# Second attention of a two-layer block: value products issued in halves over two steps, and one head in four takes its distance factor on GpSimd

**Profiler page.** The page is one execution under the profiler, slowest core; times in us unless marked ns, Lnnn a source line. Parts: engine busy times, 40 slices in busy tenths (PEclk is TensorE's granted clock), DMA queues, the critical chain, the costliest instruction groups (busy, mean ns, idle before and its releaser), DMA issues. The chain is left out here.

```text
span 1003.6 us, 23815 instructions
## 1 busy us (share of the span) xinstructions
PE 817.1 (81%) x9569; PEld 564.8 (56%) x9569; DVE 577.3 (58%) x1334; ACT 431.6 (43%) x833; POOL 177.0 (18%) x195
## 2 busy tenths in 40 slices
PE   1788877988736999989968799999999964499970
PEld 1677777877733777779936533333333323377750
DVE  5364454544565664567636687777777515543326
ACT  1232332322335664334445726666666642233321
POOL 1100000000101552000024300000000000577750
PEclk7789989999986999979977959999999985599995
DMA  7000000000003001400020000000000005211114
GB/s 184 14 2 3 3 3 2 3 3 3 3 2 105 2 1 36 139 16 1 0 64 1 6 1 3 3 2 3 2 3 3 3 1 154 80 47 48 47 39 118
DMA packets 39898, 28.83 MB, mean 29 GB/s; under 512 B 11190, under 2 KB 38170, under 8 KB 39574
## 3 DMA queue, kind: packets, MB, share of 16 engines
q1 hardware_dynamic: 33760, 21.53, 7.6%
q0 software_dynamic: 2496, 4.66, 1.7%
q10 hardware_dynamic: 3542, 1.22, 0.5%
HBM read 22.93 MB, written 4.65 MB: 27 GB/s over the span
## 5 line engine op out<-in xcount | busy, mean ns | idle before, releaser
L1256 DVE TENSOR_REDUCE a_negmax<-a_rowscores 128x1 f32<-128x512 f32 x256 | 160.8, 683 | 44.4 <-PE a_rowscores L1183 44.3
L1291 ACT ACTIVATE a_probs<-a_scoresT 128x1024 f32<-128x1024 f32 x128 | 130.8, 1023 | 71.5 <-PE a_scoresT L1203 71.5
L382 PE MATMUL a_proj<-xT,w_qkv 128*64 128x128 f32 x1536 | 101.2, 288 | 2.8 <-PEq L256 1.2
L382 PEld LDWEIGHTS a_proj<-xT,w_qkv 128*64 128x64 f32 x1536 | 89.1, 145 | 10.9 <-issue 6.3
L1183 PE MATMUL a_rowscores<-ksT,qsT 24*128 24x512 f32 x256 | 91.3, 527 | 2.7 <-DVE a_negmax L1256 1.1
L1203 PE MATMUL a_scoresT<-bias,fold 96*32 96x512 bf16 x1024 | 80.5, 392 | 0.0
L486 ACT ACTIVATE a_v<-a_proj,bqkv 128x128 f32<-128x128 f32 x128 | 36.6, 373 | 76.1 <-PE a_proj L382 76.1
L1214 PE MATMUL a_outT<-a_probs,a_vz 128*32 128x512 f32 x512 | 67.0, 600 | 0.3 <-ACT a_probs L1291 0.3
L1194 PE MATMUL a_scoresT<-qsT,ksT 26*128 26x512 f32 x256 | 65.3, 505 | 0.0
L1194 PEld LDWEIGHTS a_scoresT<-qsT,ksT 26*128 26x128 f32 x256 | 24.2, 186 | 63.9 <-issue 57.7
L505 POOL TENSOR_TENSOR a_probs<-a_probs,a_rsum 128x512 f32<-128x512 f32 x16 | 16.7, 1048 | 223.9 <-DVE a_rsum L446 223.9
(11 more groups left out here) (253 smaller groups left out, 1610.3 us busy)
## 6 DMA issues: line engine op xcount, KB each, us to landing
wg<-in_L_ffn_Wg_dram SPq DMA_DIRECT2D x16, 128.0 KB, 2.1
wu<-in_L_ffn_Wu_dram SPq DMA_DIRECT2D x16, 128.0 KB, 2.1
wd<-in_L_ffn_Wd_dram SPq DMA_DIRECT2D x16, 128.0 KB, 2.3
e_y<-y_rows SPq DMA_DIRECT2D x8, 256.0 KB, 4.9
w_qkv<-in_L_attn_w_qkv_dram SPq DMA_DIRECT2D x12, 128.0 KB, 5.1
bias<-in_att_bias_dram SPq DMA_DIRECT2D x1, 1536.0 KB, 8.8
e_wgu<-in_L_ffn_w_gate_dram SPq DMA_DIRECT2D x8, 176.0 KB, 3.0
e_wgu<-in_L_ffn_w_up_dram SPq DMA_DIRECT2D x8, 176.0 KB, 3.1
```

The costliest lines, as they stand in the source:

```text
L382: last = nc.tensor.matmul(PJ[f % 2][half * HD0:(half + 1) * HD0, j, :], w[:, c, k // 3 * 4 + j, :], xT[:, t0:t0 + P], start=True, stop=True)
L1256: nc.vector.tensor_reduce(neg[:, n % 2, w // 2, h:h + 1], slot("max", i)[:, :], AX.X, ALU.max, negate=True).then_inc(release("max", i), 1)
L1291: nc.scalar.activation(PR[:, J % 2, 2 * p:2 * p + 2, :], S2[U % 2][:, :, :], ACT.Exp).then_inc(s_e, 1)
```

**Timings so far.**

| what | value |
| --- | --- |
| time, median of 3 runs | 1005.56 us (1002.39 to 1006.93) |
| profiled execution, its own time | 1005.39 us |
| span of its profile | 1003.6 us |
| busy over the span: TensorE / VectorE / ScalarE / GpSimd | 817.1 / 577.3 / 431.6 / 177.0 us |
| second attention, from the first row maximum to the start of the last value product | 574.7 to 816.4 us |
| granted TensorE clock, 613 to 818 us | 1.00 |
| TensorE busy, 613 to 640 us | 27.00 of 27.00 us |

**Reference program.**

```python
def _L1_attn_ref(x, Wq, bq, Wkv_down, bkv_down, Wkv_up, bkv_up, Wo, bo):
    ...
    att = jnp.einsum('bhqd,bhkd->bhqk', q, k) / jnp.sqrt(jnp.float32(HEAD_DIM))
    idx = jnp.arange(Tn, dtype=jnp.float32)
    dist_signed = idx[:, None] - idx[None, :]
    log_sparse = -0.1 * jnp.log(jnp.abs(dist_signed) + 1.0)
    decay = jnp.exp(-jnp.maximum(dist_signed, 0.0) * 0.01)
    att = att + (log_sparse + jnp.log(decay + 1e-09))[None, None]
    att = jax.nn.softmax(att, axis=-1)
    out = jnp.einsum('bhqk,bhkd->bhqd', att, v)
    ...
    out = out + 0.2 * infini_out
    out = out.transpose(0, 2, 1, 3).reshape(Bn, Tn, D_MODEL)
    return out @ Wo + bo
```

**Change tried.** Four things change together.

- The distance term of the fourth head of each group is no longer added by TensorE. Its score matmul ends the sum, so the odd step of each pair has four distance matmuls and not eight. Instead, after the exponential, GpSimd multiplies this head's 128 x 512 probabilities in place by a table of the exponentials of the distance term (`near`, one more input of 1 MB, 128 x 4 x 512 f32). This is `closer`, once a pair.
- The value products of a pair, which stood in one step at full width (512 queries), are split by columns: the first half in the odd step, the second in the even step after it. Where the key block is the first of its group (j = 0) they stay whole and stand in the even step. They wait for the second exponential of their pair, and for GpSimd's product.
- The probabilities have three buffers and not two, and the exponential waits for value products three pairs back.
- GpSimd's list is put in the order copy of the values of group n, then products of group n - 1, and the copy of the group's output by ScalarE stands one step later. Two semaphores of the offsets become one.

```diff
         VZ = ph.sb("vz", [P, 2, NB, HG, RS])
-        PR = ph.sb("probs", [P, 2, HG, T])
+        PR = ph.sb("probs", [P, 3, HG, T])
         neg = ph.sb("negmax", [P, 2, NB, HG])
...
                 nc.tensor.matmul(S2[U % 2][:, h % 2, :], ksT[rows, g, b * T + j * P:b * T + (j + 1) * P],
-                                 qsT[rows, g, b * T:(b + 1) * T], start=True, stop=False)
+                                 qsT[rows, g, b * T:(b + 1) * T], start=True, stop=(h == HG - 1))

...
             if U == 0:
-                pe.wait_ge(s_c, 32)
+                pe.wait_ge(s_c, 48)
             j = U % 8 // 2
-            for i in range(2):
+            for i in range(2 - U % 2):
                 for c in range(4):
...

-        def pv(pe, J):
+        def pv_done(J):
+
+            return 7 * (J // NB) + 2 * (J % NB) + 1
+
+        def pv(pe, J, half):
             n, j = divmod(J, NB)
-            pe.wait_ge(s_e, 2 * J + 2)
+            cols = slice(half * T // 2, (half + 1) * T // 2) if j else slice(0, T)
+            if half == 0 or j == 0:
+                pe.wait_ge(s_e, 2 * J + 2)
+                pe.wait_ge(s_near, J + 1)
             if j == 0:
...
             for h in range(HG):
-                last = nc.tensor.matmul(OB[h * RS:(h + 1) * RS, :], VZ[:, n % 2, j, h, :], PR[:, J % 2, h, :],
-                                        start=(j == 0), stop=(j == NB - 1))
+                last = nc.tensor.matmul(OB[h * RS:(h + 1) * RS, cols], VZ[:, n % 2, j, h, :], PR[:, J % 3, h, cols],
+                                        start=(j == 0), stop=(j == NB - 1 and half == 1))
             last.then_inc(s_pv, 1)
...
         def turn_offsets(pe, n):
-            pe.wait_ge(s_lo, n + 1)
+            pe.wait_ge(s_lo, 2 * n + 2)
             slot_free(pe, "offsets", n)
...
-                wait(v, s_lo, n - 1)
+                wait(v, s_lo, 2 * (n - 1))
...
-                                    ALU.bitwise_and).then_inc(s_hi, 1)
-            v.wait_ge(s_hi, n + 1)
+                                    ALU.bitwise_and).then_inc(s_lo, 1)
+            v.wait_ge(s_lo, 2 * n + 1)
...
             if p == 0:
-                wait(a, s_pv, J - 1)
-            nc.scalar.activation(PR[:, J % 2, 2 * p:2 * p + 2, :], S2[U % 2][:, :, :], ACT.Exp).then_inc(s_e, 1)
+                wait(a, s_pv, pv_done(J - 3))
+            nc.scalar.activation(PR[:, J % 3, 2 * p:2 * p + 2, :], S2[U % 2][:, :, :], ACT.Exp).then_inc(s_e, 1)

...
         def o_out(a, n):
-            a.wait_ge(s_pv, NB * (n + 1))
+            a.wait_ge(s_pv, pv_done(NB * n + NB - 1))
             wait(a, s_ot, n - 1)
...
                         distances(pe, U)
-                    if U % 2 and 0 <= (U - 3) // 2 < NU1 // 2:
-                        if U == 3:
-                            pe.wait_ge(s_z, 2)
-                        pv(pe, (U - 3) // 2)
+                    if U == 3:
+                        pe.wait_ge(s_z, 2)
+                    J, half = (U - 3) // 2, (U - 3) % 2
+                    if 0 <= J < NU1 // 2 and (J % NB or half):
+                        pv(pe, J, half)
                     for kind, n in extras(U):
...
                         exps(a, U)
-                    if U % 8 == 1 and 0 <= (U - 9) // 8 < NG1:
-                        o_out(a, (U - 9) // 8)
+                    if U % 8 == 2 and 0 <= (U - 10) // 8 < NG1:
+                        o_out(a, (U - 10) // 8)
                     for kind, n in extras(U):
...
                 g.wait_ge(s_z, 2)
+                def closer(g, J):
+                    g.wait_ge(s_e, 2 * J + 2)
+                    p3 = PR[:, J % 3, HG - 1, :]
+                    nc.gpsimd.tensor_tensor(p3, p3, near[:, J % NB, :], ALU.mult).then_inc(s_near, 1)
+
+                g.wait_ge(s_c, 48)
                 for n in range(NG1):
                     b, gr = n // G1, n % G1
-                    wait(g, s_pv, NB * (n - 1))
+                    wait(g, s_pv, pv_done(NB * (n - 1) - 1))
                     src = vN[:, b * NB:(b + 1) * NB, gr * HG * HD1:(gr + 1) * HG * HD1].rearrange("p n (h d) -> p n h d", h=HG)
                     nc.gpsimd.tensor_copy(VZ[:, n % 2, :, :, 0:HD1], src).then_inc(s_vz, 1)
-                    if n % G1 == 1 and n > G1:
-                        remember(g, n // G1 - 1)
+                    if n == 0:
+                        continue
+                    for J in range(NB * (n - 1), NB * n):
+                        closer(g, J)
+                        if J == NB * (n - 1) + 1 and n % G1 == 1 and n > G1:
+                            remember(g, n // G1 - 1)
+                for J in range(NU1 // 2 - NB, NU1 // 2):
+                    closer(g, J)
                 remember(g, B - 1)
...
+            near = sb3("near", [P, NB, T])
...
+                sp.dma_start(near[:, :, :], a["att_near"]).then_inc(s_bias, 16)
...
-                       digits[:, :].bitcast(BF16).rearrange("p (k q) -> p k q", q=T), a["L1_attn_Wo"], a["L1_attn_bo"], s_bias)
+                       digits[:, :].bitcast(BF16).rearrange("p (k q) -> p k q", q=T), near, a["L1_attn_Wo"], a["L1_attn_bo"], s_bias)
...
+        "att_near": by_block(np.exp(np.ascontiguousarray(bias.T).astype(np.float64)).astype(f)),
```

More of the change, by code:

```diff
@@ L1109, with attention1 @@
 PIECES = 3
-def attention1(nc, x_nat, xT, qsT, ksT, vN, inf, ident, fold, bias, Wo, bo_in, s_c):
+def attention1(nc, x_nat, xT, qsT, ksT, vN, inf, ident, fold, bias, near, Wo, bo_in, s_c):
     NG1 = B * G1
@@ L1134, in attention1 @@
         s_wo, s_z, s_vz, s_xb = (ph.sem(n) for n in ("wout", "zeros", "v_in", "x_and_bias"))
-        s_S1, s_mx, s_hi, s_lo, s_mt, s_mo, s_m = (ph.sem(n) for n in (
-            "rowscored", "maxed", "offset_high", "offset_rest", "offsets_turned", "offsets_out", "offsets_in"))
-        s_S2, s_e, s_pv, s_o = (ph.sem(n) for n in ("scored", "exped", "pv", "o_out"))
+        s_S1, s_lo, s_mt, s_m = (ph.sem(n) for n in (
+            "rowscored", "offsets_split", "offsets_turned", "offsets_in"))
+        s_S2, s_e, s_near, s_pv, s_o = (ph.sem(n) for n in ("scored", "exped", "distanced", "pv", "o_out"))
         s_ot, s_rc, s_mem, s_nt, s_y = (ph.sem(n) for n in ("o_turned", "recip", "memory", "back", "y_"))
```

**After the run.** The edit cost 0.92% of the run time.

The changed kernel took 1015.02 us (median of 13 runs, 1007.32 to 1018.96) against 1004.84 us before (13 runs); the ratio is 1.0092, with a 95% interval of 1.0064 to 1.012. The profiled execution took 1018.7 us, its span is 1016.9 us; it lies at the slow end of its runs, and its granted TensorE clock, 0.876 on average, is the lowest of the 13.

What follows compares the result with a forecast made beforehand. TensorE carries the chain and VectorE limits the gain: 0.22 + 0.25 - 0.08 = about 0.39 us a pair, 25 us over 64 pairs, about 22 after new waits. Predicted 983.5 us, between 974 and 998.

Steps and rivals of the forecast that it cites:

- Four distance matmuls fewer and value products in halves save about 0.39 us a pair: Second attention, TensorE, steady pair of steps: 0.22 + 0.25 - 0.08 = about 0.39 us saved a pair.
- value products in halves: Second attention, TensorE: three of four value products issued twice at half width, charged 0.1 us each, 0.08 in the net.
- less of distances: TensorE in the second attention: four of 16 distance matmuls a pair removed, half of 0.44, saving 0.22 us.
- waiting row scores: Row scores wait 0.30 us a pair for a buffer VectorE still reads; spreading value products saves most, 0.25 us.
- Times 64 pairs: Second attention: the net saving of about 0.39 us a pair taken over 64 pairs gives 25 us.
- all new waits: VectorE, busy 2.5 us a pair besides offsets and divisions, close to 2.73 left: saving cut from 25 to about 22 us.
- GpSimd's product is ready in time: Product after a pair's second exponential, needed about 1.4 us later; the like-sized addition takes 1276 ns, so just fits.
- The danger that the forecast named: GpSimd's multiply takes some 2 us beside VectorE; value products wait 0.7 us a pair, 45 us, about 1028 us; slower 0.07.

**Why the prediction was wrong.**

The forecast was 983.5 us, 22 less than before; the kernel got 0.9% slower, 1015.02 us against 1004.84.

**What caused the loss.** Once a group VectorE masks the offsets (the negated row maxima), a short instruction that reads and writes SBUF, and TensorE waits to transpose the result. This mask was held while GpSimd multiplied. In the changed kernel it took 1.07 us on average from 613 to 780 us, against 0.18 before, and it ended 0.03 to 0.04 us after GpSimd's product in all 14 groups where one was running; the two masks that met no product took 0.18 us, the later of them at 598.00 us:

```profile
598.00 0.17 DVE L1270 TENSOR_SCALAR a_offsets<-a_negmax 128x16 int32<-128x16 int32 x1
...
612.72 1.26 POOL L1397 TENSOR_TENSOR a_probs<-a_probs,near 128x512 f32<-128x512 f32 x1
...
612.91 1.10 DVE L1270 TENSOR_SCALAR a_offsets<-a_negmax 128x16 int32<-128x16 int32 x1 [0.20 <-DVE a_negmax L1263]
...
632.39 1.26 POOL L1397 TENSOR_TENSOR a_probs<-a_probs,near 128x512 f32<-128x512 f32 x1
...
632.50 1.19 DVE L1270 TENSOR_SCALAR a_offsets<-a_negmax 128x16 int32<-128x16 int32 x1 [0.20 <-DVE a_negmax L1263]
```

The two products ended at 613.98 and 633.65 us, the masks beside them at 614.01 and 633.69. TensorE idled 1.14 us a group behind it. With one added wait, so that GpSimd multiplies after the split (the mask and the subtraction behind it), and all work in place, the ratio to the kernel before went from 1.0092 to 0.9919, some 17 us; with the product left out it was 0.9911. Turning the offsets a step later, with the hold in place, left it at 1.0114. So the hold is the main cause of the loss, partly through TensorE's clock, as said below. The order of TensorE's list costs something too, but is not enough for it, and the product itself is not the cost.

The Trainium skill has a rule that bears on this in "Trainium Architecture — The Big Picture", section "What this means for kernel authors": the port pair that VectorE and GpSimd share is "an exclusive lock (not a bandwidth split)". This case's trace agrees: the mask, started during a product, ended with it, 0.03 to 0.04 us behind. Which VectorE instructions can use two read ports the Trainium skill says in "VectorE: DVE Perf Modes", section "Mode 2×_2P": one with a single input, from SBUF, may, and one that reads PSUM cannot. The trace agrees with that, with 0.18 us turned into 1.1 for the mask and 683 against 684 ns for the maxima, which read PSUM. That it is a port was not tried here; that it is the overlap was.

**The steps of the forecast, one by one.**

- *Four distance matmuls fewer and value products in halves save about 0.39 us a pair.* Right for the pair that was read: 3.12 us became 2.69, with 0.33 us less of distances (0.22 forecast), 0.23 less of waiting row scores (0.25) and 0.13 more of value products in halves (0.1). Six of a group's eight steps went from 9.37 to 8.15 us. Spreading did feed VectorE: between 613 and 780 us its maxima waited 8.7 us for TensorE, against 30.9.
- *Times 64 pairs.* This is the step that failed. One pair in four holds the split and the turning of the offsets, and it was not priced: the forecast took 3 us off its 25 for all new waits, and put at nothing what GpSimd's product does to VectorE. The two steps of that pair grew from 4.27 to 5.60 us: +1.33, against -1.22 for the other six. A plain group (eight steps at the upper clock, without the work that ends a batch) went from 13.64 to 13.74 us. The gain was eaten there before the clock came in. Of the 1.33 us, 0.91 is the hold (the two steps took 4.69 us with the product behind the split). The other 0.42 stays without it: TensorE reaches the transposes with no value product in front of them (0.24 us idle), and the next row scores wait for VectorE (1.10 us instead of 0.50). This second part is read from the traces; no run tried it alone.
- *GpSimd's product is ready in time.* Right: it took 1270 ns, near the 1276 ns of the addition it was sized by, and value products waited for it 1.5 us in the whole run. The danger that the forecast named, a product of 2 us that keeps value products waiting, was the wrong one: GpSimd cost almost nothing by being late and much by holding VectorE.
- *TensorE's clock* was not in the forecast. In the profiled executions 14 groups, from one copy of turned offsets to another, took 195.84 us before (601.78 to 797.62) and 210.33 after (600.15 to 810.48). A plain group differs by only 0.1 us, 1.4 in all; some 13 us are six groups that ran partly at the lower clock, 19.67 us the longest. This execution, at 1018.7 us, is one of the two slowest of 13; most others lost less. With the product behind the split these 14 groups took 188.44 us: 14 x 0.92 = 12.9 us back from the hold, and about 9 from the clock, where some 4 us of falls remained.
- *The size without the hold.* Even so the gain is about 8 us (0.9919), not 22: 0.82 us a group and not the 1.56 of four pairs at 0.39, because the pair that turns the offsets lost 0.42 us where it was to gain; over 16 groups that is 13 us, less some 4 that the clock took in two of them.

What stays open is the clock in part. Its long fall, from about 616 us, stood right behind a 1.16 us gap of TensorE that ended at 614.28 us, and with the hold removed neither was there. But nine of the changed kernel's 14 such gaps had no fall behind them; two shorter falls came with the product behind the split, where the gaps were 0.22 to 0.37 us, and one with the product left out. So in these profiles the clock falls more often with the hold, and the gap alone does not decide it. Why an execution has more or fewer of them, which may account for the spread from 1007 to 1019 us (granted clock 0.897 in the shortest, 0.876 and 0.883 in the two longest), was not settled.

**What to carry to other kernels.**

Before work moves to GpSimd, list what VectorE does from SBUF to SBUF while it runs, however small: a mask of 16 values a partition waited out a 1.27 us product, and everything behind it in VectorE's list and in TensorE's waited too. It costs one wait to keep the two apart, and that alone turned 0.9% slower into 0.8% faster. And a sum read from one iteration in the middle has to be made for the exceptional one as well, here the one with the transposes and the hand-over.

**What the runs showed of the hardware.**

- A VectorE instruction of 0.18 us from SBUF to SBUF took 0.87 to 1.19 us when GpSimd's multiplication of 128 x 512 values (1.27 us) had started before it, and ended 0.03 to 0.04 us after it, 14 times of 14. VectorE's maxima over PSUM (683 against 684 ns) ran beside the same products unharmed.
- After one gap of 1.16 us TensorE's granted clock fell from 1.00 to 0.50 for about 13 us, though it was then given work without a break (6.00 of 6.00 us busy from 618 to 624 us). Four of the 13 other gaps of 1.06 to 1.16 us had shorter falls behind them, nine had none.
